# Turns of two samples in lockstep replaced by two streams of four samples with a standing offset

**Trace summary.** One profiled execution on the slowest core, in us unless ns is written; L12 is line 12 of the kernel. 1 busy time (PEld: TensorE's weight loads), 2 busy tenths in 40 slices (PEclk: granted clock), 3 DMA queues, 4 the chain that ended last, 5 costly groups with the idle time before them and its releaser, 6 DMA issues. The chain is left out here.

```text
span 2759.2 us, 34637 instructions
## 1 busy us (share of the span) xinstructions
PE 2002.0 (73%) x13731; PEld 1422.7 (52%) x13731; DVE 1337.6 (48%) x2563; ACT 674.2 (24%) x1041; POOL 267.2 (10%) x260
## 2 busy tenths in 40 slices
PE   7788687878785770458888888888668686868692
PEld 3555565656564330336656656656545454545461
DVE  6888544444446338745325343344243535353445
ACT  2222132323232228002212312212103030303132
POOL 0344200000000004110000000000100101010104
PEclk9998788888887785679999999999866767676796
DMA  4000313131311000020000000000130000000233
GB/s 156 0 1 1 113 69 107 74 108 74 104 76 34 0 0 0 0 96 2 1 8 2 1 9 1 1 9 1 29 110 1 22 0 22 0 22 0 66 108 115
DMA packets 66136, 106.39 MB, mean 39 GB/s; under 512 B 13895, under 2 KB 48030, under 8 KB 66014
## 3 DMA queue, kind: packets, MB, share of 16 engines
q1 hardware_dynamic: 53775, 85.44, 9.0%
q10 hardware_dynamic: 9170, 10.84, 1.4%
q0 software_dynamic: 3072, 8.39, 1.0%
HBM read 52.30 MB, written 52.35 MB: 38 GB/s over the span
## 5 line engine op out<-in xcount | busy, mean ns | idle before, releaser
L1434 POOL TENSOR_TENSOR sq_out<-S,q 128x512 f32<-128x512 f32 x64 | 89.4, 1402 | 189.1 <-ACT S L1416 189.1
L1366 PE MATMUL banks<-work,minus_same_block 128*128 128x512 f32 x128 | 73.8, 660 | 39.5 <-DVE work L1319 39.5
L348 DVE TENSOR_REDUCE second_q_tok<-banks 128x4 f32<-128x512 f32 (+1 forms) x96 | 90.5, 1016 | 15.3 <-PE banks L196 15.0
L103 ACT ACTIVATE second_xT<-banks 128x512 f32<-128x512 f32 x24 | 14.3, 597 | 326.1 <-PE banks L96 326.1
L357 DVE RECIPROCAL second_r<-banks 128x256 f32<-128x256 f32 x32 | 56.1, 1752 | 74.7 <-PE banks L273 74.7
L137 POOL TENSOR_TENSOR second_rstd<-second_mv,minus_half 128x2 f32<-128x2 f32 x24 | 16.5, 689 | 761.6 <-DVE second_mv L128 761.6
L96 PE MATMUL banks<-ident,third_x 128*128 128x128 f32 x96 | 22.6, 380 | 93.1 <-DVE third_x L1800 77.7
L1455 PE MATMUL banks<-ident,gmax 128*1 128x128 f32 x5 | 1.7, 331 | 111.0 <-DVE gmax L1550 51.7
L1416 ACT ACTIVATE S<-work 128x512 f32<-128x512 f32 x64 | 40.4, 631 | 155.1 <-DVE work L1327 155.1
L1369 PEld LDWEIGHTS banks<-v,spread 128*128 128x128 f32 x256 | 53.3, 208 | 39.1 <-issue 34.8
L137 POOL TENSOR_TENSOR first_rstd<-first_mv,minus_half 128x2 f32<-128x2 f32 x32 | 22.1, 689 | 526.6 <-DVE first_mv L128 526.6
(11 more groups left out here) (490 smaller groups left out, 4890.6 us busy)
## 6 DMA issues: line engine op xcount, KB each, us to landing
rows<-zero_rows SPq DMA_DIRECT2D x4, 9728.0 KB, 30.6
xr<-rows SPq DMA_DIRECT2D x47, 128.0 KB, 2.0
rows<-yr SPq DMA_DIRECT2D x47, 128.0 KB, 1.7
first_mask_u<-in_mask SPq DMA_DIRECT2D x16, 240.0 KB, 4.3
first_maskT_u<-in_maskT SPq DMA_DIRECT2D x8, 480.0 KB, 7.0
w2e<-in_w2e ACTq DMA_DIRECT2D x1, 2304.0 KB, 20.4
xT_all<-in_xT SPq DMA_DIRECT2D x4, 512.0 KB, 6.6
x_all<-in_x SPq DMA_DIRECT2D x1, 2048.0 KB, 13.8
```

What stands on the lines that cost most here:

```text
L348: dve.tensor_reduce(dst, src, X, ALU.max, negate=True).then_inc(g(L + "_mx", s), 1)
L1366: pe.matmul(b.pst[:, bank, :], lhsT=b.minus_same_block[:, :], rhs=b.work[:, c, :], start=True, stop=False, skip_group_check=True)
L1434: pool.tensor_tensor(two(b.sq_out[:, c, :]), b.S[:, h, 2 * i:2 * i + 2, :], wide(at(b.q0, h, n)), ALU.mult).then_inc(g("s_q", n), 1)
```

**Starting point.**

| | before |
|---|---|
| median of 3 runs | 2764.38 us |
| profiled execution, its own time | 2760.97 us |
| its span in the trace | 2759.2 us |
| TensorE (PE) busy | 2002.0 us (73%) |
| VectorE (DVE) busy | 1337.6 us (48%) |
| ScalarE (ACT) busy | 674.2 us (24%) |
| GpSimd (POOL) busy | 267.2 us (10%) |
| mean granted TensorE clock | 0.818 |

**Reference program.**

```
layer 0: x = norm(x + scan(x) / 2), x = norm(x + bidirectional_flow(x, ctx)), x = norm(x + linear(x))
layer 1: x = norm(x + block_attention(x)), x = norm(x + cross(x, ctx, mask[b, head, q, k])), x = norm(x + quantised_ffn(x))
layer 2: x = norm(x + causal_attention(x, value width 64)), x = norm(x + cross(x, ctx, shared mask)),
         x = norm(x + ternary_ffn(x))            # weights rounded to -1, 0, 1 by their mean size
layer 3: x = norm(x + rotary_attention(x)), x = norm(x + softmax(x ctx) ctx),
         x = norm(x + shared_experts(x) + top-2 of 16 experts(x))
```

**Change tried.**

`side_by_side` becomes `in_order`: each step of a program now yields a planned place in time, and the steps of all programs are merged by it on every engine. The turns are no longer a hardware loop with a region per turn, but straight code in one region: sample n runs in stream n % 2 as its n // 2-th sample, planned at a period after the one ahead of it in its stream. The second stream starts half a period later in the first group, and 60 us later (of a planned 226.6) in the last group. Second and third groups become one region, `phase_last`. Semaphores are not cleared between samples; their waits count on. Samples are normalised in place in `x_all`. The weights of the second and third group are all loaded at the start of the region, the rounding of the ternary weights moves from VectorE to GpSimd, the mask conversion of ScalarE is in four parts instead of two, and the routed experts' weights, which share memory with those of layer 2, are loaded once layer 2 is through.

```diff
-def side_by_side(programs):
-    live = list(programs)
+def in_order(programs):
+    live = [[next(p), n, p] for n, p in enumerate(programs)]
     while live:
-        for p in list(live):
-            if next(p, "end") == "end":
-                live.remove(p)
+        first = min(live, key=lambda e: (e[0], e[1]))
+        place = next(first[2], "end")
+        if place == "end":
+            live.remove(first)
+        else:
+            first[0] = max(place, first[0])
...
+class Sample:
+    def at(self, name, n):
+        semaphore, first, total, last = self.find(name)
+        return self.turn * total + first + n
+    def before(self, name):
+        semaphore, first, total, last = self.find(name)
+        return (self.turn - 1) * total + last
...
-    b.x = pair("x", [P, TILES, D])
+    b.x = [b.x_all[:, n * TILES:(n + 1) * TILES, :] for n in range(NB)]
...
+        period = heads_end + NORM
+        place = lambda n: (n // SB) * period + (n % SB) * period / 2
...
-        with nc.Fori(0, NB // SB) as i:
-            region(nc, turn(i))
+        region(nc, body)
...
+        h2a, h2x, h3a = (b.heads[L] for L in ("L2a", "L2x", "L3a"))
+        causal = 1.4
+        causal_end = causal + CAUSAL + h2a.length
+        cross = causal_end + CROSS
...
+        shared = context_end + NORM
+        period = shared + SHARED + 1.5
+        place = lambda n: (n // SB) * period + (n % SB) * SHIFT
...
+            def pe_program(pe, n):
+                s, gn, at = n % SB, Sample(g, n, n // SB, LAST), place(n)
+                first = lambda name: pe.wait_ge(g("in_" + name), landed[name]) if n < SB else None
+                yield from enter_pe(pe, gn, b, s, 3, at, "L3f_x")
...
+                yield from causal_pe(pe, gn, b, s, "in", at + causal)
...
+                yield from ternary_pe(pe, gn, b, s, "L2x", at + ternary)
+                yield from norm_pe(pe, gn, b, s, "L2f", 3, at + ternary_end + NORM - 1.3)
...
+                yield from rotary_pe(pe, gn, b, s, "L2f", at + rotary)
...
+                in_order([pe_first(pe)] + [pe_program(pe, n) for n in range(NB)])
...
-        with nc.Fori(0, NB // SB) as i:
-            region(nc, turn(i))
+        region(nc, body)
```

More of the change, by code:

```diff
@@ L41 @@
 SB = 2
+SHIFT = 60
 DV2 = 64
@@ new lines, in straight @@
+def straight(program):
+    for place in program:
+        pass
+PER_SAMPLE = {"ctx": 32, "mask_in": 48, "scattered": 64, "L1x_mask": 4,
[4 rows of a table added]
+PER_SAMPLE.update({f"{L}_{n}": u for L, u in (("L1x", 2), ("L2x", 2), ("L2a", 4), ("L3a", 4))
+                   for n in ("s", "st", "pv", "o")})
+PER_SAMPLE.update({f"{L}_{n}": m for L in ("L1x", "L2x") for n, m in (("mx", 4), ("e", 2))})
+OF_LAYERS = ("out", "var", "rstd", "x", "xt", "xT")
+OF_HEADS = ("q", "k", "v", "kTp", "qTp", "s", "mx", "mT", "qm", "st", "e", "pv", "o")
@@ new lines, with per_sample, counted_on @@
+FIRST = {"layers": ("L0x", "L0f", "L1a", "L1x"), "heads": ("L1x",)}
+LAST = {"layers": ("L2a", "L2x", "L2f", "L3a", "L3x", "L3f"), "heads": ("L2a", "L2x", "L3a")}
+def per_sample(name):
+    return PER_SAMPLE.get(name, TILES if name.endswith("_x") else 1)
+def counted_on(layers, heads):
+    orders = {kind: layers for kind in OF_LAYERS}
+    orders.update(xt=("in",) + layers[:-1], xT=("in",) + layers[:-1])
+    orders.update({kind: tuple(L for L in layers if L != "L3f") for kind in ("var", "rstd")})
+    orders.update({kind: heads for kind in OF_HEADS})
+    table = {}
+    for kind, order in orders.items():
+        counts = [per_sample(f"{L}_{kind}") for L in order]
+        for k, L in enumerate(order):
+            table[f"{L}_{kind}"] = "layer_" + kind, sum(counts[:k]), sum(counts), sum(counts[:k + 1])
+    return table
@@ new lines, with __init__, find, __call__ @@
+class Sample:
+    def __init__(self, g, n, turn, group=None):
+        self.g, self.n, self.turn = g, n, turn
+        self.counts = counted_on(**group) if group else {}
+    def find(self, name):
+        count = per_sample(name)
+        return self.counts.get(name, (name, 0, count, count))
+    def __call__(self, name, s):
+        return self.g(self.find(name)[0], s)
+    def at(self, name, n):
[4 more added lines that the diff above has]
+        return (self.turn - 1) * total + last
@@ L96, in norm_pe, with enter_pe, norm_act, add_bias @@
             last = pe.transpose(b.ps[s][:, bank, c * SEQ + t * P:c * SEQ + (t + 1) * P],
-                                b.x[s][:, t, c * P:(c + 1) * P], b.ident[:, :])
+                                b.x[g.n][:, t, c * P:(c + 1) * P], b.ident[:, :])
     last.then_inc(g(L + "_xt", s), 1)
-def norm_act(act, g, b, s, L, bank):
-    act.wait_ge(g(L + "_xt", s), 1)
+def enter_pe(pe, g, b, s, bank, at, last):
+    yield at
+    if g.turn:
+        pe.wait_ge(g(last, s), g.before(last))
+    for t in range(TILES):
+        for c in range(DC):
+            ins = pe.transpose(b.ps[s][:, bank, c * SEQ + t * P:c * SEQ + (t + 1) * P],
+                               b.x[g.n][:, t, c * P:(c + 1) * P], b.ident[:, :])
+    ins.then_inc(g("in_xt", s), 1)
+def norm_act(act, g, b, s, L, bank, at):
+    yield at
+    act.wait_ge(g(L + "_xt", s), g.at(L + "_xt", 1))
     act.activation(b.xT[s][:, :, :].rearrange("p c n -> p (c n)"), b.ps[s][:, bank, :], ACT.Copy)\
        .then_inc(g(L + "_xT", s), 1)
[L107 to L114, removed]
+def add_bias(dve, link, g, b, s, prev, bias):
+    if prev:
+        dve.wait_ge(g(prev + "_x", s), g.at(prev + "_x", TILES))
+    link(dve.tensor_tensor(b.r[s][:, :, :], b.x[g.n][:, :, :], bias.unsqueeze(1).to_broadcast([P, TILES, D]), ALU.add))
+def norm_dve(dve, link, g, b, s, L, bank, at, biased=False, half=False, valid=None):
+    yield at
+    r, x, st, mv, rstd = b.r[s], b.x[g.n], b.st[s], b.mv[s], b.rstd[s]
     out = b.ps[s][:, bank, :].rearrange("p (t n) -> p t n", t=TILES)
-    dve.wait_ge(g(L + "_out", s), 1)
+    dve.wait_ge(g(L + "_out", s), g.at(L + "_out", 1))
     if biased:
@@ L154, in __init__ @@
         self.out_bank = 3 if halves == 1 else 2
+        self.score, self.max, self.again, self.exp, self.value, self.output = places
+        self.second = self.units * (self.score + self.max)
+        self.third = self.second + 2.2
+        self.unit = self.again + self.exp + self.value + self.output
+        self.last = self.third + self.units * self.unit
+        self.length = self.last + (5.1 if halves == 1 else 7)
     def sees(self, t, k):
@@ L272, in heads_pe @@
                             weights = b.ones[0:ks, 0:SLOT]
-                        last = pe.matmul(ps[j * SLOT:(j + 1) * SLOT, bank, at + first:at + SEQ], lhsT=weights,
+                        last = pe.matmul(ps[j * SLOT:(j + 1) * SLOT, bank, lo + first:lo + SEQ], lhsT=weights,
                                          rhs=b.PT[s][0:ks, j, (n + k) * SEQ + first:(n + k + 1) * SEQ],
@@ L276, in heads_pe @@
         last.then_inc(g(L + "_pv", s), 1)
-        yield
-    pe.wait_ge(g(L + "_o", s), h.units)
+    yield at + h.last
+    pe.wait_ge(g(L + "_o", s), g.at(L + "_o", h.units))
     if h.halves == 1:
@@ L284, in heads_pe @@
         last.then_inc(g(L + "_ot", s), 1)
-        yield
-        pe.wait_ge(g(L + "_on", s), 1)
+        yield at + h.last + 2.1
+        pe.wait_ge(g(L + "_on", s), g.at(L + "_on", 1))
         for c in range(DC):
@@ L291, in heads_pe @@
         last.then_inc(g(L + "_ont", s), 1)
-        yield
-        pe.wait_ge(g(L + "_oT", s), 1)
+        yield at + h.last + 3.3
+        pe.wait_ge(g(L + "_oT", s), g.at(L + "_oT", 1))
         nC, oT = DC, b.oT[s]
@@ L621, in flow_pe, with flow_act @@
     last.then_inc(g("L0x_hq", s), 1)
[L622 to L626, removed]
+    for f, feat in enumerate((xT, b.hqT[s], b.xhq[s], b.xhc[s])):
+        yield at + (8.8, 10.5, 12.2, 13.9)[f]
+        if f == 1:
+            pe.wait_ge(g("L0x_hqT", s), g.at("L0x_hqT", 1))
+        if f >= 2:
+            pe.wait_ge(g("L0x_f", s), g.at("L0x_f", f - 1))
+        for t in range(TILES):
             for i in range(DC):
                 last = pe.matmul(ps[:, 0, t * D:(t + 1) * D], lhsT=feat[:, i, t * P:(t + 1) * P],
-                                 rhs=b.w["L0x"][:, 2 * f + i, :], start=(f + i == 0), stop=(f == 3 and i == 1),
+                                 rhs=b.w["L0x"][:, 2 * f + i, :], start=(f + i + t == 0), stop=(f == 3 and i == 1),
                                  skip_group_check=True)
     last.then_inc(g("L0x_out", s), 1)
-    yield
-def flow_act(act, g, b, s):
+def flow_act(act, g, b, s, at):
     ps = b.ps[s]
-    act.wait_ge(g("L0x_nm", s), 1)
+    yield at + 3
+    act.wait_ge(g("L0x_nm", s), g.at("L0x_nm", 1))
     for t in range(TILES):
@@ L977, in scatter_pool, with split_biases @@
             pool.indirect_dma_start(b.rows, bass.IndirectOffsetOnAxis(b.slot[s][:, t, k:k + 1], 0),
-                                    b.x[s][:, t, :], None).then_inc(g("scattered", s), 16)
+                                    b.x[g.n][:, t, :], None).then_inc(g("scattered", s), 16)
```

(108 more changed lines are left out.)

1123 lines of the change are left out of this document (536 added, 587 removed), and 4 rows, old and new, of the table PER_SAMPLE.

**Estimate beforehand.** The prediction took TensorE's pace as the bound, 92% busy in the last region: 2764 us less 77 in the first group and 299 in the last region gave 2388; it predicted 2385 us, range 2290 to 2510.

**Effect.** Run time went up by 1.6%.

The changed kernel took 2805.25 us, median of 4 runs (2797.84 to 2807.97), against 2761.99 us for the kernel before (4 runs, 2753.55 to 2764.65). The ratio is 1.0158, 95% interval 1.0127 to 1.0188: slower by 1.6%.

What follows compares the result with a forecast made beforehand.

Steps and rivals of the forecast that it cites:

- TensorE is the busiest engine and idles in the turns: In the three groups, TensorE is busiest but idles 33, 31 and 39 us per turn, times four turns 412 us.
- the seams cost and go away: Between turns TensorE idles, as from 452.1 to 461.0 us, part of the 412 us; the change removes these gaps.
- lets one stream's matmuls fill the other's waits: First group and last region: TensorE sets the pace, 92% busy in the last; 77 and 299 us less.
- the clock: Last region: third group's work runs near clock 0.94 instead of 0.68, 74 us instead of 101.8 per pair.
- The strongest way to end slower: Wrong planned times stall engines, 60 us in each of eight pair-periods: 2860 us; chance of any slower result 0.05.

**Why the prediction was wrong.**

The forecast was 2385 us, faster; measured were 2805.25 us, slower by 1.6%. Below, a seam is the place where one turn of the kernel before ends in a barrier and the next begins, and the last region is the stage that holds the work of the second and the third group.

**That TensorE is the busiest engine and idles in the turns** held: it was idle for 33, 31 and 39 us of a turn before.

**That the seams cost and go away** held. In the rebuilt stages TensorE waited for 8 us or more twelve times before, 167 us in all, and never in the changed kernel. With everything of the change kept but both streams at the same stage, a pair of the last region took 309.8 us, against 191.0 + 140.4 = 331.4 in two turns of before.

**The step that failed is "lets one stream's matmuls fill the other's waits. So the pace becomes TensorE's. I take it 92% busy."** It took for granted that an engine picks whatever is ready. In this kernel each engine runs one instruction stream whose order was fixed when the program was built, by planned places in time. The Trainium skill says of the engines, in "Trainium Architecture — The Big Picture", section "Inside one NeuronCore", that each has an instruction stream of its own and that they meet only at semaphores. The trace agrees: in the lines below TensorE starts a matmul only when VectorE has written its input, and keeps to its own order meanwhile. The timeline of the changed kernel shows what this does. Columns: start, length, instruction, and in brackets the idle time before it and what ended it.

```profile
472.95 0.60 ACT L860 ACTIVATE first_hqT<-banks 128x512 f32<-128x512 f32 x1 [3.30 <-PE banks L561]
...
475.25 0.59 ACT L860 ACTIVATE first_xhq<-banks 128x512 f32<-128x512 f32 x1
...
480.17 0.69 DVE L472 TENSOR_TENSOR first_oN<-banks,first_ri 128x512 f32<-128x512 f32 x1
...
480.92 0.66 PE L391 MATMUL banks<-ident,first_oN 128*128 128x128 f32 x4 [1.18 <-DVE first_oN L472]
...
481.41 1.06 PE L832 MATMUL banks<-first_xhq,first_hqT 128*128 128x128 f32 x8
```

L832 needs only `first_hqT` and `first_xhq`, and both are written by 475.84 us. It belongs to one stream; L391, which stands ahead of it in TensorE's order, belongs to the other and has to wait for VectorE until 480.92. So TensorE stands still for 1.18 us with eight matmuls ready behind the wait, and for 0.81 us more just before, at L385. The same pause of 1.18 us comes back every 68 us, with each sample. When every wait of TensorE in the changed last region is followed back through the semaphores' updates, about 60 of the 275 us that it waited were spent with the other stream's next step ready (the wait at the region's start is left out). With both streams at the same stage it was about 15 of 204, and with the offset kept but the order made from measured durations about 12 of 212. In the rest both streams' next steps were waiting; how much of that the fixed orders of VectorE and ScalarE cause was not isolated.

What became of the idle time shows it in the whole of the two rebuilt stages. TensorE's waits of 5 us and more fell from 196 to 12 us, since the seams were gone, but those under 5 us rose from 252 to 402 us. The long pauses were not filled but traded for short ones.

In the steady pair of the changed last region, TensorE was thus 83% busy (276.35 of 334.10 us) and idle for 58 us, where the prediction had 20. In the first group a pair took 136.0 us with 27 us idle, where the prediction had 106 us in all.

**The second term that was mis-sized is the clock.** The prediction had the third group's work run near the second group's granted clock of 0.94, since TensorE would pause less often; its work for a pair of the last region came to 233 us, and measured were 276. The whole last region had 0.82 before and got 0.80. Before, half of the last region's idle time stood in thirteen waits of 5 us and more; now nearly all of it was scattered in shorter ones over the whole stretch, and the clock fell more often: 58 times in the last region, against 31 before. The windows of the changed kernel show two such falls:

```profile
1586.50:1589.90 3.40, 3.22 (x8) 2.52 (x8) 0.98 (x1) 0.13 (x1) 0.00 (x0) 0.50 0.02 5
1589.90:1593.30 3.40, 1.76 (x26) 0.98 (x24) 2.91 (x8) 0.00 (x0) 0.72 (x1) 1.00 0.00 0
1593.30:1600.10 6.80, 5.43 (x28) 5.10 (x32) 1.90 (x5) 1.85 (x3) 0.00 (x0) 0.50 0.00 0
1600.10:1610.30 10.20, 6.12 (x98) 4.08 (x90) 5.02 (x11) 3.69 (x9) 0.69 (x1) 1.00 0.10 26
1610.30:1617.20 6.90, 5.65 (x48) 4.24 (x52) 3.40 (x18) 1.01 (x3) 0.00 (x0) 0.51 0.00 0
```

In the second line the clock is granted in full (2.4 GHz) and TensorE is busy for 1.76 of 3.40 us, since it waits 3.01 us for a norm, from 1591.67 to 1594.67; then the clock is at half (1.2 GHz). The fourth and fifth lines repeat it: 6.12 of 10.20 us busy at the full clock, and half the clock after that. The Trainium skill, in "TensorE: Matmul & The Clock Gate", section "What's actually happening", puts it as "the default state is throttled, and activity releases the throttle". The trace agrees: behind the 1.76 of 3.40 us busy the clock is 0.50, and behind the 5.43 of 6.80 us busy in the third line it is 1.00 again. That a busier TensorE gets more of the clock was right in the prediction (with both streams at the same stage the first group had 0.93, against 0.84 before); wrong was that the change would make it so. At the half clock the same matmuls take longer, so the 1047.36 us of TensorE time in the second and third groups before became 1119.68.

**The strongest way to end slower, in the prediction,** was that the planned order makes an engine stand at one stream's wait while the other's work is ready, 2860 us. That is the mechanism that came; it had been given a chance of 0.05 together with every other way to be slower. It had no term for the clock, through which much of the loss came.

**The main cause, shown by runs.** The order of the steps is what made the change slower. Two streams at different stages need an order that lets each engine find a ready step next, and the planned places did not give one. With the two streams put at the same stage, and all else of the change kept, the kernel took 2566.82 us, ratio 0.9316 to the kernel before; the last region fell from 1404.5 to 1263.3 us. With the streams left at different stages in the last region but the order there made from measured durations, and the first group at equal stages, it took 2555.24 us and the last region 1250.0 us. This shows the order as the cause for the last region; for the first group only the offset and the planned order together are shown to cost (589.3 us, against 484.4 at equal stages). With the planned order and an offset of 20 us planned in place of 60, the last region still took 1370.4 us. Why the plan does no harm at equal stages was not tested; a likely reason is that both streams there run the same list of steps one behind the other, so that a step planned too short is too short in both, and the alternation stays right.

How the loss divides can be read from the run at equal stages: of the 246 us between it and the changed kernel in the two rebuilt stages, 161 are TensorE busy time on the same matmuls, and 85 are idle time. Of the 161, about 147 are the clock, by an estimate: TensorE was busy at the half clock for 654 us in the changed kernel's two stages and for 361 us at equal stages, and half of the difference is 147. (Taken off in the same way, it leaves the first group's matmuls 363 to 366 us and the last region's 871 to 886 us in all six kernels, so the estimate holds to some 15 us.) The clock's part was not taken away by itself in any run.

An offset in a fitting order gained little over none. It made a steady pair of the last region 13 us shorter (296.4 against 309.8 us) but costs a stretch with one stream alone at either end: the region took 1250.0 us against 1263.3, and the latter holds a wait of 31.5 us for set-up work that the former does not have.

**What to carry to other kernels.**

Removing barriers and offsetting streams are two changes, and only the first paid here: with the streams at the same stage and the rest of the change kept, the kernel took 191 us less than before. Where the order on each engine is fixed in the program, a wait is filled by the other stream only if its ready step stands next in that order; so count idle time as recoverable only after looking at what stands behind each wait. If streams are to stand at different stages, make the order from measured step lengths and compare the time of a steady pair, not the planned one; otherwise keep them at the same stage, where the simple alternation was good enough here. And a list of steps must keep every order that no semaphore guards: lists of this kind for the first group gave a kernel with a wrong output.

**What the runs showed of the hardware that was not expected.**

The same 8818 matmuls of the second and third groups' work were busy for 1019.85, 1029.19, 1047.36, 1076.53 and 1119.68 us in five kernels, at mean granted clocks of 0.85, 0.86, 0.82, 0.83 and 0.80. So scattered pauses were paid for twice, as idle time and as slower matmuls after them, and none of them had to be long: the longest TensorE wait for another engine in the changed last region was 4.5 us. In the kernel before, idle time was cheaper: TensorE idled longer there (330 against 285 us), half of it in thirteen waits of 5 us and more, and was busy at the half clock for 338 us against 470. The number of falls is a poor measure of this: at equal stages the last region had 47, more than the 31 before, with less time at the half clock (376 against 503 us). Nor does the sum of the idle time tell it: with the offset of 20 us TensorE idled for 294 us in the last region, more than the 285 us of the changed kernel, and had 480 us at the half clock, not 575.
